# A two-layer language-model tower on one core: high and low fp16 halves turned by DMA transposes, one residual buffer per parity, five PSUM banks in rotation

## The edit

Halves are now made before turning: ScalarE writes the high and GpSimd the low fp16 half of `n`, `p`, `n2` and both `sel` in natural layout, and the SyncE queue turns each half by a DMA transpose, 28 for a loop step. `x` keeps the 32 x 32 route. The copy of the residual into `h1` on ScalarE goes away: `h` and the residual `res` have one buffer for each parity, and attention, biases and the feed-forward product are added in place. Products take turns in five PSUM banks, and the tower has three. The loop runs two steps at a time.

```diff
-FFN_BANK = (4, 5, 0, 1)
-QUERY_BANK = (2, 3, 4, 5)
-ATTEND_BANK = (0, 1, 2, 3)
-VALUE_BANK = (4, 5, 0, 1)
+FFN_BANK = (4, 0, 1, 2)
+QUERY_BANK = (3, 4, 0, 1)
+ATTEND_BANK = (2, 3, 4, 0)
+VALUE_BANK = (1, 2, 3, 4)
...
+        h = [sb(f"h{p}", [P, NT, T]) for p in range(2)]
+        res = [sb("res0", [P, NT, T]), w_sb[:, 2 * NT:3 * NT, :]]
...
 # SyncE
-            def move_blocks(dst, src, turned, b, moved):
-                sp.wait_ge(turned, 4 * b + 4)
-                for i in range(NT):
-                    for m in range(NT):
-                        sp.dma_start(dst[m * BLK:(m + 1) * BLK, i, :], src[i * BLK:(i + 1) * BLK, m, :]
-                                     ).then_inc(moved, 16)
+            def turn_p(b, j):
...
+                sp.wait_ge(p_high, 4 * b + (j + 1))
+                settle()
+                sp.dma_start_transpose(pt_hi[:, :, half(j)], p_hi[:, j, :]).then_inc(pt_landed, 16)
+                sp.wait_ge(p_split, 4 * b + (j + 1))
+                settle()
+                sp.dma_start_transpose(pt_lo[:, :, half(j)], p_lo[:, j, :]).then_inc(pt_landed, 16)
...
+            def step(b, p, S=True, G=True, TW=True, FR=True):
+                g, e = b + 2, b + 3
+                if S:
+                    for j in range(NT):
+                        turn_p(b, j)
+                if FR:
+                    move_x(e)
+                if G:
+                    store(b - 1, 1 - p, 0)
+                    store(b - 1, 1 - p, 1)
+                if FR:
+                    turn_sel(e, 0)
+                if G:
+                    store(b - 1, 1 - p, 2)
+                    store(b - 1, 1 - p, 3)
+                if TW:
+                    turn_sel(g, 1)
+                    turn_n(g, p, 0)
+                    turn_n(g, p, 1)
+                    turn_n(g, p, 2)
+                if S:
+                    turn_n2(b, 0)
+                if TW:
+                    turn_n(g, p, 3)
+                if S:
+                    turn_n2(b, 1)
+                    turn_n2(b, 2)
+                    turn_n2(b, 3)
...
 # GpSimd (n_rest, n2_rest and sel_rest alike)
+            def p_rest(b, j):
+                pool.wait_ge(p_high, 4 * b + (j + 1))
+                if j == 0 and not early(b, 1):
+                    pool.wait_ge(pt_landed, 128 * b)
+                nc.gpsimd.tensor_tensor(out=p_lo[:, j, :], in0=prob[:, j, :], in1=p_hi[:, j, :],
+                                        op=ALU.subtract).then_inc(p_split, 1)
...
 # TensorE
-            def sel_transpose(f, w):
-                pe.wait_ge(softpos_step[w], SOFTPOS_STEPS * (f + 1))
-                transpose4(fr[1], lambda c: sel[:, c, :], sel_t_ready)
...
+            def extension(g, w):
+                pe.wait_ge(sel_landed[w], 32 * g + 32)
...
+            def attend(b, j):
+                if j == 0:
+                    pe.wait_ge(pt_landed, 128 * b + 128)
...
 # ScalarE
-            def begin_h1(b):
-                act.wait_ge(h_attn_ready, 4 * b + 4)
-                for j in range(NT):
-                    nc.scalar.activation(h1[:, j, :], h_attn[:, j, :], ACT.Copy).then_inc(h1_begun, 1)
...
 # VectorE
-            def turn_blocks(dst, src, j, ready, ready_at, turned):
-                dve.wait_ge(ready, ready_at)
-                nc.vector.transpose(dst.rearrange("p m (c j b) -> p j c m b", c=NT, j=NT)[:, j, :, :, :].bitcast(U32),
-                                    src[:, j, :].rearrange("p (c m a) -> p c m a", c=NT, m=NT).bitcast(U32)
-                                    ).then_inc(turned, 1)
...
-            def nt_rest_moved(b, c):
-                low(rows(nt_lo[:, c, :]), chunk(n_t[:, :, 0:T], c), rows(nt_hi[:, c, :]), nt_high, 4 * b + (c + 5),
-                    nt_split)
```

More of the change, by code:

```diff
@@ L271, in load_qk, with settle, move_x @@
                                  ).then_inc(qk_loaded[c], 16)
+            def settle():
+                sp.sem_inc(sp_passed, 1)
+            def move_x(e):
+                sp.wait_ge(x_turned, e + 1)
+                settle()
+                if not early(e, 1):
+                    sp.wait_ge(h_x_ready, e)
+                    settle()
+                    sp.wait_ge(x_split, e)
+                    settle()
+                for i in range(NT):
+                    for m in range(NT):
+                        sp.dma_start(x_t[m * BLK:(m + 1) * BLK, i, :], x_blk[i * BLK:(i + 1) * BLK, m, :]
+                                     ).then_inc(x_moved, 16)
@@ new lines, in turn_sel @@
+            def turn_sel(i, w):
+                sp.wait_ge(sel_high[w], i + 1)
+                settle()
+                if not early(i, 1):
+                    sp.wait_ge(ext_ready, 2 * i + (w - 1))
+                    settle()
+                sp.dma_start_transpose(sel_t_hi[w][:, :, :], sel_n_hi[w][:, :]).then_inc(sel_landed[w], 16)
+                sp.wait_ge(sel_split[w], i + 1)
+                settle()
+                sp.dma_start_transpose(sel_t_lo[w][:, :, :], sel_n_lo[w][:, :]).then_inc(sel_landed[w], 16)
@@ new lines, in turn_n @@
+            def turn_n(g, p, j):
+                if j == 0 and not early(g, 2):
+                    sp.wait_ge(scores_ready, 4 * g - 4)
+                    settle()
+                sp.wait_ge(n_high, 4 * g + (j + 1))
+                settle()
+                sp.dma_start_transpose(nt_hi[p][:, :, half(j)], n_hi[:, j, :]).then_inc(nt_landed, 16)
+                sp.wait_ge(n_split, 4 * g + (j + 1))
+                settle()
+                sp.dma_start_transpose(nt_lo[p][:, :, half(j)], n_lo[:, j, :]).then_inc(nt_landed, 16)
@@ new lines, in turn_n2 @@
+            def turn_n2(b, j):
+                if j == 0 and not early(b, 1):
+                    sp.wait_ge(f_ready, 4 * b)
+                    settle()
+                sp.wait_ge(n2_high, 4 * b + (j + 1))
+                settle()
+                sp.dma_start_transpose(n2t_hi[:, :, half(j)], n2_hi[:, j, :]).then_inc(n2t_landed, 16)
+                sp.wait_ge(n2_split, 4 * b + (j + 1))
+                settle()
+                sp.dma_start_transpose(n2t_lo[:, :, half(j)], n2_lo[:, j, :]).then_inc(n2t_landed, 16)
@@ L273, in _, with store @@
+            def store(b, p, j):
+                sp.wait_ge(y_ready, 4 * b + (j + 1))
+                sp.dma_start(out[b, half(j), :], res[p][:, j, :]).then_inc(y_stored, 16)
             load_qk(0)
@@ L313, in _ @@
[L313 to L318, removed]
-            for j in range(NT):
-                sp.wait_ge(y_ready, 4 * (B - 1) + (j + 5))
-                sp.dma_start(out[B - 1, half(j), :], y_last[:, j, :]).then_inc(y_stored, 16)
-            sp.wait_ge(y_stored, 64 * (B + 1))
+            turn_sel(0, 1)
@@ new lines, in _ @@
+            step(-1, 1, S=False, G=False)
+            step(0, 0, G=False)
+            with sp.Fori(0, (LAST - FIRST + 1) // 2) as k:
+                step(2 * k + 1, 1)
+                step(2 * k + 2, 0)
+            step(B - 5, 1)
+            step(B - 4, 0)
+            step(B - 3, 1, FR=False)
+            step(B - 2, 0, TW=False, FR=False)
+            step(B - 1, 1, TW=False, FR=False)
+            for j in range(NT):
+                store(B - 1, 1, j)
+            sp.wait_ge(y_stored, 64 * B)
@@ new lines, in n2_rest, with add_attention_bias @@
+            def n2_rest(b, j):
+                pool.wait_ge(n2_high, 4 * b + (j + 1))
+                if j == 0 and not early(b, 1):
+                    pool.wait_ge(n2t_landed, 128 * b)
+                nc.gpsimd.tensor_tensor(out=n2_lo[:, j, :], in0=n2[:, j, :], in1=n2_hi[:, j, :],
+                                        op=ALU.subtract).then_inc(n2_split, 1)
+            def add_attention_bias(f, p):
+                pool.wait_ge(h_ext_ready, 2 * f + 2)
+                if early(f, 1):
+                    pool.wait_ge(bias_ready, 4)
+                if not early(f, 2):
+                    pool.wait_ge(y_stored, 64 * f - 64)
+                for j in range(NT):
+                    nc.gpsimd.tensor_tensor(out=res[p][:, j, :], in0=h[p][:, j, :], in1=attn_bias[:, :],
+                                            op=ALU.add).then_inc(res_ready, 1)
@@ new lines, in add_ffn_bias @@
+            def add_ffn_bias(b, p):
+                if early(b, 1):
+                    pool.wait_ge(ffn_loaded, 32)
+                for j in range(NT):
+                    pool.wait_ge(n2_ready, 4 * b + (j + 1))
+                    nc.gpsimd.tensor_tensor(out=res[p][:, j, :], in0=res[p][:, j, :], in1=b_ffn_sb[:, :],
+                                            op=ALU.add).then_inc(h1_ffn_ready, 1)
+            gather(0)
+            gather(1)
+            sel_rest(0, 0)
+            gather(2)
@@ new lines, in _, with step @@
+            sel_rest(0, 1)
+            sel_rest(1, 0)
+            for j in range(NT):
+                n_rest(0, j)
+            def step(b, p, S=True, G=True, QV=True, TW=True, FR=True, more=True):
+                f, g, e = b + 1, b + 2, b + 3
+                if G:
```

(365 more changed lines are left out.)

1021 lines of the change are left out of this document (265 added, 756 removed).

## The computation

```python
x = emb_table[ids] * sqrt(128) + positional_encoding        # gathered, [512, 128]
x = transpose(x)                                            # [128, 512]
xc = conv1d(x, conv_w, causal, taps=3) + conv_b
y0 = concat(x,  einsum('jt,jk->kt', softmax(x,  axis=0), spos0))
y1 = concat(xc, einsum('jt,jk->kt', softmax(xc, axis=0), spos1))
h = concat(y0, y1)                                          # [512, 512]
n = layernorm(h)
q, k, v = split(n @ w_qkv.T + b_qkv)
h = h + softmax(q @ k.T / sqrt(512)) @ v @ w_out.T + b_out
n2 = layernorm(h)
scale = mean(abs(weight))
w = clip(round(weight / scale), -1, 1) * scale
h = h + n2 @ w.T + bias
```

## Baseline

| what | value |
|---|---|
| time, median of 3 runs | 1969.69 us (1968.09 to 1969.74) |
| span of the profiled execution | 1966.3 us |
| ACT busy | 952.2 us (48%) |
| POOL busy | 768.6 us (39%) |
| low half on POOL, `pt_lo`, 128 x 512 | 1462 ns |
| low half on POOL, `n2t_lo`, 128 x 512 | 1312 ns |
| bias addition on POOL, `h_attn` | 1489 ns |
| bias addition on POOL, `h_ffn` | 1266 ns |
| indirect gather on POOL, one of four for a sequence | 1016 ns |
| block moves by DMA (`w_sb<-w_sb`), issue to landing | 2.1 us |
| granted TensorE clock, 940 to 960 us | 1.00 |

### Profiler output for the unedited kernel

How to read it: one execution, slowest core, us unless ns; L and a number is a source line. 1 busy time by engine, 2 the same in 40 slices (tenths; PEclk the granted TensorE clock), 3 DMA queues, 4 the chain that set the end, 5 groups by cost and what they waited for, 6 DMA issues and landing times. The chain is left out here.

```text
span 1966.3 us, 28849 instructions
## 1 busy us (share of the span) xinstructions
PE 1799.0 (91%) x8114; PEld 806.0 (41%) x8114; DVE 1760.3 (90%) x3567; ACT 952.2 (48%) x1899; POOL 768.6 (39%) x641
## 2 busy tenths in 40 slices
PE   9999989899999989899999999999999999999998
PEld 4434334344344434344344343444343443443444
DVE  4889999999999999999999999999999999998876
ACT  3444545544554444545454545545454545454433
POOL 1434443343443344433434433434443434433321
PEclk9999999999999999999999999999999999999999
DMA  4023232333232333332333332332333332323312
GB/s 142 14 71 89 69 101 69 85 90 85 75 101 61 94 84 83 84 92 66 97 81 83 88 80 75 99 83 77 94 77 78 93 88 69 101 66 84 86 54 65
DMA packets 97238, 160.94 MB, mean 82 GB/s; under 512 B 28224, under 2 KB 28736, under 8 KB 97216
## 3 DMA queue, kind: packets, MB, share of 16 engines
q1 hardware_dynamic: 93120, 152.28, 29.4%
q0 software_dynamic: 4096, 8.40, 1.7%
HBM read 14.82 MB, written 33.55 MB: 25 GB/s over the span
## 5 line engine op out<-in xcount | busy, mean ns | idle before, releaser
L356 POOL TENSOR_TENSOR h_ffn<-h,b_ffn_sb 128x512 f32<-128x512 f32 x124 | 157.0, 1266 | 416.6 <-DVE h L1183 416.6
L437 PE MATMUL mm<-nt_hi,q_hi 128*128 128x512 f16 x512 | 208.9, 408 | 80.0 <-DVE v_lo L1007 79.9
L349 POOL TENSOR_TENSOR h_attn<-h,attn_bias 128x512 f32<-128x512 f32 x128 | 188.0, 1489 | 194.2 <-ACT h L898 188.5
L809 ACT ACTIVATE n<-h,rstd 128x512 f32<-128x512 f32 x128 | 104.1, 813 | 276.7 <-DVE rstd L1201 276.7
L437 PE MATMUL mm<-v_hi,pt_hi 128*128 128x512 f16 x512 | 195.2, 381 | 35.8 <-DVE pt_lo L1007 28.3
L381 POOL TENSOR_TENSOR pt_lo<-prob,pt_hi 128x512 f16<-128x512 f32 x93 | 133.5, 1462 | 192.1 <-ACT pt_hi L739 192.1
L438 PE MATMUL mm<-nt_lo,q_hi 128*128 128x512 f16 x512 | 206.7, 404 | 0.0
L439 PE MATMUL mm<-nt_hi,q_lo 128*128 128x512 f16 x512 | 206.6, 404 | 0.0
L523 PE MATMUL mm<-tern,n2t_hi 128*128 128x512 f16 x512 | 195.5, 382 | 11.5 <-DVE n2t_lo L1007 10.3
L438 PE MATMUL mm<-v_lo,pt_hi 128*128 128x512 f16 x512 | 195.5, 382 | 0.0
L439 PE MATMUL mm<-v_hi,pt_lo 128*128 128x512 f16 x512 | 195.3, 381 | 0.0
(11 more groups left out here) (152 smaller groups left out, 3662.6 us busy)
## 6 DMA issues: line engine op xcount, KB each, us to landing
w_sb<-w_sb SPq DMA_DIRECT2D x480, 96.0 KB, 2.1
prob<-w_sb SPq DMA_DIRECT2D x496, 64.0 KB
n<-w_sb SPq DMA_DIRECT2D x496, 64.0 KB, 2.0
out_h<-y SPq DMA_DIRECT2D x124, 256.0 KB, 2.2
w_sb<-in_w_qkv SPq DMA_DIRECT2D x8, 256.0 KB, 4.6
gathered_sb<-in_emb,idx POOLq DMA_INDIRECT x128
w_sb<-in_w_qkv SPq DMA_DIRECT2D x1, 1024.0 KB, 5.4
w_sb<-in_w_out_t SPq DMA_DIRECT2D x1, 1024.0 KB, 8.1
```

What stands on the lines that cost most here:

```text
L349: nc.gpsimd.tensor_tensor(out=h_attn[:, j, :], in0=h[:, j, :], in1=attn_bias[:, :], op=ALU.add).then_inc(h_attn_ready, 1)
L356: nc.gpsimd.tensor_tensor(out=h1_ffn[:, j, :], in0=h1[:, j, :], in1=b_ffn_sb[:, :], op=ALU.add).then_inc(h1_ffn_ready, 1)
L437: nc.tensor.matmul(dst[:, :], a_hi(c), b_hi(c), start=(c == 0), stop=False)
L809: nc.scalar.activation(n2[:, j, :], h1[:, j, :], ACT.Identity, bias=rstd2[:, 4, j:j + 1], scale=rstd2[:, 3, j:j + 1]).then_inc(n2_ready, 1)
```

## Measured

The kernel now needs 8.5% more time.

The changed kernel took 2136.39 us (median of 4 runs, 2134.11 to 2137.56) against 1969.21 us before. The ratio is 1.0847, with a 95% interval of 1.0831 to 1.0862: slower by 8.5%.

A forecast was written before the change was run, and what follows sets the result against it. The prediction took TensorE and an overfull VectorE to set the pace together. With VectorE off the path, 1770 us of TensorE busy time plus 55 us idle gave 1825 us, 8 times in 10 between 1765 and 1985.

The forecast's parts named there:

- VectorE relieved: On VectorE: losing block transposes and low halves of turned operands takes it from 1760.3 to about 1350 us, off the path.
- The idle time left: On TensorE: fixed order, second `sel` and both ends of the kernel keep 50 to 60 us idle, summed as 55.
- the right chain: On the one queue: the second `sel` suffers first, with about 14 us of TensorE work to hide it.
- Most probably they overlap: The 28 DMA transposes of a step: overlap expected; with none, 59 us at 2.1 us each from issue to landing.
- The rival that was put for slower: On the queue: each transpose holds it 2.3 us, 64 us a step, about 2080 us; chance of slower 0.21.
- TensorE's busy time: On TensorE: four `sel` transposes fewer a sequence save 25 to 30 us, from 1799.0 to about 1770 us.

## Afterwards

### Why the prediction was wrong

The forecast was 1825 us, within 1765 to 1985, and faster with a chance of 0.76. The changed kernel took 2136.39 us.

**The main cause.** All DMA transposes, the 16 moves of `x` and the stores are issued by one queue in program order, and the moves of `x`, not needed for another 35 us, stand ahead of the transposes of the second `sel`, which TensorE wants some 8 us after it is written. In the step read, the moves held the queue for 10.05 us, `sel` was issued 12.7 us after it was written, and TensorE stood for 8.16 us. Over the span that wait is 243.9 us in 30 steps. With those moves put behind `sel`, and nothing else changed, the wait was gone and the kernel took 1826.14 us, 7.3% less than the kernel before.

**VectorE relieved: right.** The forecast put VectorE at 1350 us and off the path; it measured 1254.8 us, and the waits on it, 144 us before, shrank to start-up and 0.9 us. With the queue's order mended TensorE is idle for 102.9 us instead of 167.3 us before, and busy for 1721.7 instead of 1799.0 us. How much of this the relief of VectorE gave, beside the fewer matmuls and the new banks and buffers, no run separates.

**The idle time left: the step that failed.** The forecast said that the fixed order, the second `sel` and both ends would keep 50 to 60 us idle. It was 339.4 us: 243.9 us for the second `sel`, 57.7 us in which the first extension waits for ScalarE's copy of the convolution (a wait that the kernel before did not have and the forecast put at nothing), and most of the rest at start-up and end. The text had named the right chain, "the second `sel`, behind the transposes of `p`, the moves of `x` and the stores on one queue", with about 14 us of TensorE work to hide it, and then did not sum that chain. Eight transposes of `p` at 1.3 us, 10 us of moves, stores, and the first `sel` come to some 26 us on the queue from 888.1 us, against a `sel` whose high half was written at 901.8 us and which was wanted at 910 us. The 10 us could have been read beforehand: in the kernel before, a timeline of the queue shows 16 block moves taking 10.0 us to issue.

**"Most probably they overlap": half right, and the half that was wrong mattered.** The transposes do overlap in flight: each lands 2.4 us after its issue, and the next is issued after 1.3 us. The forecast's only price was 2.1 us from issue to landing, and with overlap taken as likely its sum has no term for the queue. But the issue itself holds the queue for 1.2 us, and in the rows read no issue starts before the one ahead has ended. What adds up on this queue is the time of issue, not the time to landing.

**The rival that was put for slower: right end, wrong mechanism.** It had the queue full, 28 transposes at 2.3 us and 2080 us in all. The queue is not full: 28 at 1.3 us, 16 moves and four stores are about 49 us, in a step of 64.8 us, and the same transfers ran in a step of 54.2 us with the moves behind `sel`. That the step came out at about the 64 us of this rival is luck. Order made it slow, not amount. Leaving out 12 of the 16 moves with the order kept gave 1849.33 us, and turning the second `sel` on TensorE as before, with all moves in their place, gave 1852.05 us.

**The clock: not in the sum.** After the 8 us stand in the step read TensorE ran 12 matmuls some 0.43 instead of 0.22 us apart, at a granted clock of 0.51 instead of 1.00. The same 7898 matmuls were busy for 1794.2 us with the wait and 1721.7 us without it: 72.5 us. If all of that is put down to the 30 waits, one costs about 10.5 us for 8.1 us of standing ((243.9 + 72.5) / 30).

That the reordered kernel's 1826 us meets the forecast's 1825 us is partly luck: TensorE's busy time was put at 1770 us and is 1721.7 us there (the kernel has 216 fewer matmul instructions, where the forecast took off four a sequence, 128), its idle time at 55 us and is 102.9 us.

### What to carry to other kernels

When work moves from an engine to a DMA queue, draw that queue like an engine: issue times in program order, against the time at which each transfer's data is ready and the time at which it is wanted. What is urgent goes before what has slack; here ten microseconds of moves with 35 us of slack, set ahead of a transfer with 8 us, cost 14.5% of the kernel's time (2136 against 1826 us). And where all engines have idle time and the kernel is slow, look at the queue's rows in the chain of work: here its share was 37%, and 1% with the moves put behind `sel`.

### What the runs showed of the hardware

A DMA transpose of a 128 x 512 fp16 tile held the queue for 1.2 us, twice a move of a 32 x 128 fp32 block (0.59 us), and landed after 2.4 us. The Trainium skill, "Advanced Engine Details and Errata", section "X-Bar Transpose (TRN2)", states that on trn2 transposing DMAs are as fast as regular ones. The landing is near that: 2.4 us for a transpose of 128 KB beside 2.2 us for a store of 256 KB. The time of issue is not: 1.2 us beside some 0.5 us for such a store (two in 0.95 us), and it was the issue that set the pace here.

With the transposes in place of most block moves the DMA packets rose from 97238 to 538598 for 174.80 instead of 160.94 MB. Their time on the hardware queue, as a share of 16 engines' span, rose from 29.4% of 1966.3 us to 34.1% of 2133.6 us, which is 578 to 728 us: over five times as many packets took a quarter more of the DMA engines' time.

Two VectorE operations on 128 x 512 elements became slower without a change of their own arithmetic: the embedding went from 673 to 1617 ns, and the low half of `x` from 712 to 1614 ns. In the step read both run from 880.2 to 883.6 us, while GpSimd adds the feed-forward bias (four additions in 5.85 us from 878.88 us). The subtraction that follows the embedding went the other way, from 1547 to 900 ns. That the two engines hinder each other where their operations meet is a guess that no run isolated.
